# Attention kernel: 64-row products by the low half of G, and both sums with x behind them

### Which function is being tuned?

```python
# x: (8, 4096, 512) float32; D = 64
h = layernorm(x)
Q, K, V = h @ wq.T, h @ wk.T, h @ wv.T            # (8, 4096, 64) each
energy  = einsum('bnd,bne->bde', K, V)            # no softmax: linear attention
context = einsum('bnd,bde->bne', Q, energy) * sqrt(3 / D)
x = x + einsum('bnd,ed->bne', context, wo)        # the sum with x
x = x + moe(layernorm(x), gate_w, experts)        # sinkhorn routing; not touched here
```

### Which lines change?

In steps 18 to 127, except those with s % 16 == 1, the product by g_lo takes 64 rows only: the high rows of Q. The Q of a pair's second tile is kept with its low part above its high part, so that its high rows are rows 64 to 127, while the first tile's are rows 0 to 63. Both g_lo products then stand at the end of the step's second half, one after the other. (Low part of Q times g_lo is left out.) VectorE's order in these steps, ScalarE's order of the squares, and the order of the three weights change too; ScalarE copies the second tile's Q once more in every step.

```diff
-        qkv = sb("qkv", [P, 2, 2, 3, 2, D], F16)
+        qkv = sb("qkv", [P, 2, 4 * 3 + 1, D], F16)
...
+        def high_and_low(s):
+            u = qkv[:, s % 2, 0:4 * 3].rearrange("p (n a) d -> p n a d", a=2)
+            return u[:, :, 0, :], u[:, :, 1, :]
+        def one_row(s, i, m):
+            n = 2 * (3 * i + m) + (i == 1 and m == 2)
+            return qkv[:, s % 2, n:n + 2].rearrange("p a d -> p (a d)")
+        def in_halves(s):
+            return s < NPAIR and s >= LAG and s % PB != 1
...
-            for m, w in enumerate((wq, wk, wv)):
+            for m, w in enumerate((wk, wv, wq)):
...
 # ScalarE
             def qkv_high(s):
                 act.wait_ge(s_qkv, s + 1)
-                nc.scalar.activation(qkv[:, s % 2, :, :, 0, :].rearrange("p t m d -> p (t m) d"),
+                nc.scalar.activation(high_and_low(s)[0],
                                      p_qkv[s % 2][:, QKV0:QKV0 + 6 * D].rearrange("p (m d) -> p m d", m=6),
                                      ACT.Copy, scale=SQ / (SY * SW))
+                nc.scalar.activation(qkv[:, s % 2, 4 * 3], p_qkv[s % 2][:, QKV0 + 5 * D:QKV0 + 6 * D],
+                                     ACT.Copy, scale=SQ / (SY * SW))
...
-                if a2:
+                if in_halves(s - 1):
+                    square(m - 1, 1)
+                if a2 and not in_halves(s):
                     square(m, 0)
...
                 if a2:
-                    square(m, 1)
+                    square(m, 0 if in_halves(s) else 1)
...
 # VectorE
+                if in_halves(s):
+                    if s + 1 < NPAIR:
+                        rest(s + 1, 0)
+                    if s + 3 < NPAIR:
+                        x_stats(s + 3, 0)
+                    add(m, 0)
+                    qkv_rest(s)
+                    if s + 1 < NPAIR:
+                        rest(s + 1, 1)
+                    add(m, 1)
+                    if s + 3 < NPAIR:
+                        x_stats(s + 3, 1)
+                        x_moments(s + 3)
+                    continue
...
 # TensorE
+            def attend_high(m, i):
+                if m > 0:
+                    pe.wait_ge(s_x1, 2 * m + i - 1)
+                nc.tensor.matmul(p_out[i][:, :], qT[:, m % RING, i], g_hi[:, m // PB % 2, 0:E], start=True, stop=False)
+            def attend_low(m):
+                for i in range(2):
+                    r = slice(i * D, (i + 1) * D)
+                    nc.tensor.matmul(p_out[i][:, :], qT[r, m % RING, i], g_lo[r, m // PB % 2, 0:E],
+                                     start=False, stop=True).then_inc(s_o, 1)
...
-                    if a2:
+                    if in_halves(s):
+                        attend_high(m, i)
+                        if i == 1:
+                            attend_low(m)
+                    elif a2:
                         attend(m, i)
```

More of the change, by code:

```diff
@@ L871, in qkv_rest @@
                 dve.wait_ge(s_lg, s + 1)
-                nc.vector.scalar_tensor_tensor(qkv[:, s % 2, :, :, 1, :].rearrange("p t m d -> p (t m) d"),
+                nc.vector.scalar_tensor_tensor(high_and_low(s)[1],
                                                p_qkv[s % 2][:, QKV0:QKV0 + 6 * D].rearrange("p (m d) -> p m d", m=6),
-                                               SQ / (SY * SW), qkv[:, s % 2, :, :, 0, :].rearrange("p t m d -> p (t m) d"),
+                                               SQ / (SY * SW), high_and_low(s)[0],
                                                ALU.mult, ALU.subtract).then_inc(s_ql, 1)
@@ L1378, in energy_and_qT @@
                 for i in range(2):
-                    ins = nc.tensor.transpose(p_qT16[:, i * P:(i + 1) * P], qkv[:, q % 2, i, 0].rearrange("p a d -> p (a d)"),
-                                              ident16[:, :])
+                    ins = nc.tensor.transpose(p_qT16[:, i * P:(i + 1) * P], one_row(q, i, 2), ident16[:, :])
                 ins.then_inc(s_qt, 1)
@@ L1384, in energy_and_qT @@
                 for i in range(2):
-                    ins = nc.tensor.matmul(p_en[:, 0:P], qkv[:, q % 2, i, 2].rearrange("p a d -> p (a d)"),
-                                           qkv[:, q % 2, i, 1].rearrange("p a d -> p (a d)"), start=first and i == 0,
+                    ins = nc.tensor.matmul(p_en[:, 0:P], one_row(q, i, 1), one_row(q, i, 0), start=first and i == 0,
                                            stop=last and i == 1)
```

### What did one profiled run look like?

One profiled execution on the slowest core, in us unless ns is written; L12 is line 12 of the kernel. 1 busy time (PEld: TensorE's weight loads), 2 busy tenths in 40 slices (PEclk: granted clock), 3 DMA queues, 4 the chain that ended last, 5 costly groups with the idle time before them and its releaser, 6 DMA issues.

```text
span 1148.2 us, 26217 instructions
## 1 busy us (share of the span) xinstructions
PE 966.7 (84%) x7780; PEld 706.1 (61%) x7781; DVE 978.8 (85%) x2167; ACT 727.1 (63%) x1832; POOL 757.8 (66%) x1257
## 2 busy tenths in 40 slices
PE   7999999999999999999857742232689999999994
PEld 6988888888888888888623321112545555555552
DVE  5999999999999999999877777788867777777773
ACT  3557777777777777777774355514656565656552
POOL 7876679798787987879659950000056666676664
PEclk9999999999999999999987775566979999999998
DMA  5546767677676777767483100000045555455541
GB/s 183 154 136 232 251 227 251 229 242 255 229 250 229 249 240 238 245 233 245 191 328 130 62 1 0 0 0 0 10 138 169 166 168 165 161 172 169 169 147 41
DMA packets 59323, 192.44 MB, mean 168 GB/s; under 512 B 10462, under 2 KB 10462, under 8 KB 59232
## 3 DMA queue, kind: packets, MB, share of 16 engines
q1 hardware_dynamic: 42912, 143.30, 37.3%
q0 software_dynamic: 16320, 47.98, 12.8%
HBM read 103.43 MB, written 93.32 MB: 171 GB/s over the span
## 4 chain that ended last, share of the span: by engine, by line
DVE 45%; PE 25%; issue 12%; POOL 11%; ACT 4%; POOLq 1%; DMA 1%; SPq 0%; DVEq 0%; ACTq 0%
DVE y_pair L868 10%; DVE stats L858 10%; DVE big L879 10%; DVE qkv L872 4%; POOL big L583 3%; POOL qT L548 2%; POOL qT L539 2%; PE bank L1531 2%; PE q_banks L1554 2%; PE q_banks L1553 2%; PE q_banks L1555 2%; PE bank L1555 2%; PE bank L1554 2%; PE bank L1553 2%; DVE mvx L863 2%
## 5 line engine op out<-in xcount | busy, mean ns | idle before, releaser
L1334 PE MATMUL q_banks<-w_hi,y_pair 128*128 128x200 f16 x1024 | 257.6, 252 | 4.6 <-DVE g_lo L892 4.0
L1335 PE MATMUL q_banks<-w_lo,y_pair 128*128 128x200 f16 x1024 | 257.5, 251 | 0.0
L1336 PE MATMUL q_banks<-w_hi,y_pair 128*128 128x200 f16 x1024 | 257.4, 251 | 0.0
L583 POOL DMA_INDIRECT big<-out_dram,idx_g x104 | 106.6, 1025 | 174.8 <-ACT idx_g L780 141.8
L646 ACT ACTIVATE squares<-big,mvx 128x512 f16<-128x512 f32 x256 | 186.1, 728 | 51.9 <-DVE big L879 51.5
L427 POOL TENSOR_SCALAR y<-big,nm,rs 128x512 f32<-128x512 f32 x256 | 194.7, 768 | 14.0
L639 ACT ACTIVATE y_pair<-bank 128x512 f16<-128x512 f32 x256 | 152.8, 597 | 78.7 <-PE bank L1320 78.7
L868 DVE TENSOR_TENSOR y_pair<-bank,y_pair 128x512 f16<-128x512 f32 x256 | 174.4, 681 | 9.8 <-ACT y_pair L639 9.7
L858 DVE BATCH_NORM_STATS2 stats<-big 128x6 f32<-128x512 f32 x256 | 174.4, 682 | 0.0
L1320 PE MATMUL bank<-ident,y 128*128 128x128 f32 x1024 | 156.5, 276 | 2.2 <-POOL y L427 1.3
L1320 PEld LDWEIGHTS bank<-ident,y 128*128 128x128 f32 x1024 | 122.7, 141 | 55.7 <-POOL y L427 19.9
(11 more groups left out here) (289 smaller groups left out, 2467.3 us busy)
## 6 DMA issues: line engine op xcount, KB each, us to landing
big<-in_L_attn_x_dram SPq DMA_DIRECT2D x128, 512.0 KB, 4.4
out_dram<-big SPq DMA_DIRECT2D x128, 512.0 KB, 2.9
big<-in_L_ffn_experts_dram SPq DMA_DIRECT2D x8, 1024.0 KB, 5.3
big<-out_dram,idx_g POOLq DMA_INDIRECT x104, 3.4
out_dram<-big,idx_s POOLq DMA_INDIRECT x100, 2.8
big<-in_L_attn_wo_dram SPq DMA_DIRECT2D x2, 128.0 KB, 2.7
big<-in_L_attn_wq_dram SPq DMA_DIRECT2D x1, 128.0 KB, 2.6
big<-in_L_attn_wk_dram SPq DMA_DIRECT2D x1, 128.0 KB, 2.8
```

Source lines behind the costliest of these rows:

```text
L583: pool.indirect_dma_start(xg[:, j], None, rows, bass.IndirectOffsetOnAxis(ap=idx_g[:, j:j + 1], axis=0), bounds_check=B * N - 1, oob_is_er ...
L1334: nc.tensor.matmul(o, y_hi[:, k % 4, f], w_hi[:, c, w], start=c == 0, stop=False)
L1335: nc.tensor.matmul(o, y_hi[:, k % 4, f], w_lo[:, c, w], start=False, stop=False)
L1336: ins = nc.tensor.matmul(o, y_lo[:, k % 4, f], w_hi[:, c, w], start=False, stop=c == CH - 1)
```

### How long did it take before?

| | us |
|---|---|
| median of three runs (1150.77 to 1152.02) | 1152.0 |
| the profiled execution | 1149.96 |
| its span | 1148.2 |
| TensorE (PE) busy | 966.7 |
| VectorE (DVE) busy | 978.8 |
| ScalarE (ACT) busy | 727.1 |
| GpSimd (POOL) busy | 757.8 |

### Faster or slower?

Run time went up by 0.67%.

| | before | after |
|---|---|---|
| median of four runs, us | 1151.38 (1150.59 to 1152.02) | 1158.86 (1157.27 to 1159.78) |
| ratio, 95% interval | | 1.0067 (1.0054 to 1.0080) |
| the profiled execution / its span, us | 1149.96 / 1148.2 | 1158.11 / 1156.4 |

What follows compares the result with a forecast made beforehand. VectorE was taken to set the pace at 4.24 us a step; 0 from TensorE, at most 2 us from fewer waits and 1 us lost gave no measurable change: 1152.5 us, between 1148.5 and 1159.0 us.

Steps and rivals of the forecast that it cites:

- the sum behind the range: Whole kernel: 0 from TensorE, at most 2 us from fewer waits, 1 us lost, giving 1152.5 us.
- VectorE sets the pace at 4.24 us a step: Rewritten steps 18 to 127: VectorE's instructions follow one another with no wait shown, so a step takes 4.24 us.
- VectorE executes the same instructions in another order, and its step stays at 4.24 us: Rewritten steps: reordering VectorE's instructions was claimed to leave its step time unchanged at 4.24 us.
- Loads keep a margin of about 0.1 us at the longest landing, with 0.5 us lost: Loads behind the second sum: margin shrinks from 1.7 to about 0.1 us, mostly holding, 0.5 us lost.
- the way to a slower time: Loads land late, VectorE waits 0.1 us in each of 104 steps, time 1162 us; chance of slower 0.38.
- TensorE is relieved by 0.22 us a step, 23 us in all, of which nothing reaches the end: In 104 steps overlapping 64-row products save TensorE 0.22 us each, 23 us in all, only widening its wait for y.
- ScalarE's extra copy is absorbed, but for 1 us in the first 18 steps: ScalarE's small added copy per step fits in its waits, except perhaps some 1 us lost in the first 18 steps.
- At most 2 us from fewer waits: Whole kernel: the sum's term for gain from fewer waits, at most 2 us.
- The steps that form G keep their order: Once a batch: these steps keep their old order; VectorE's longest wait there totals 4.4 us, six times, 120 to 540 us.

### Why the forecast of no change was wrong

The main cause of the 7.5 us: VectorE's new order asks for GpSimd's y sooner, and where GpSimd is slow there is no room left for that. A pair's path runs from VectorE's moments through GpSimd's normalised y, TensorE's transposes and ScalarE's high part to VectorE's low part one step later. In the kernel before, the first tile's sum (0.57 us) stood in VectorE's order between the moments and both low parts that come after them. The change moved both sums behind the low parts that they had stood ahead of, and so both low parts were due about 0.6 us sooner after the moments, while the path to them did not become shorter in the steps in question.

GpSimd also assembles the routing logits, a piece to a step. Where seven pieces of 1.1 us and more follow one another, once in each batch but the first, its own step takes 4.31 us and more in both kernels, so it falls behind VectorE's 4.24. In the kernel before it came to be 1.2 us late and VectorE hardly waited; in the changed kernel the room ends at 0.7 to 0.9 us, and VectorE has to go at GpSimd's pace. Six steps in each of these batches, 36 in all, go from 4.244 to 4.356 us, 4.0 us together. With the assembling taken out of the loop the six steps were back at 4.25 us. Giving the room back by moving one sum behind the moments (with one more buffer, so that loads stay in time) brought them to 4.244 us too, and the kernel from 1158.6 to 1154.35 us. In the step after one that forms G (each batch's matrix, formed once in 16 steps) the missing sum left VectorE idle for 0.64 us instead of 0.28, another 2.6 us over seven steps; this part is read from the traces, and no run undid it.

The time of 1158.86 us lies inside the range that was stated, 1148.5 to 1159.0 us, 0.14 us below its top. That is luck: the sum behind the range had no term for a wait for y.

Point by point:

- VectorE sets the pace at 4.24 us a step: right. Every step without G that nothing delays takes 4.24 us in both kernels. But that VectorE showed no wait did not mean that it had room: GpSimd was 1.17 us late in the very step that was looked at.
- "VectorE executes the same instructions in another order, and its step stays at 4.24 us": this is the step that failed. The same instructions keep the same sum only while each finds its input ready. The deadline of one input was worked out, the loads; the other input of the step's new first instruction, the transposed y, was not, although GpSimd's y was already named as the late party for TensorE. The 36 steps behind the slow stretches of GpSimd took 4.356 us, and the step after one that forms G 4.934 us where it had been 4.557.
- Loads keep a margin of about 0.1 us at the longest landing, with 0.5 us lost: right in substance. No wait of VectorE for a load is long enough to be listed from 120 to 540 us, and one more buffer took only about 1 us off the loop. With 0.6 us less room (the first statistics of a step put ahead of its first low part) the loads were late for 5.8 us in shown waits, and the time was 1164.67 us.
- Hence the way to a slower time was named wrongly: late loads at 1162 us. With one more buffer alone, which issues each load a step earlier, the time stayed at 1158.60 us, so they are not the cause.
- TensorE is relieved by 0.22 us a step, 23 us in all, of which nothing reaches the end: the second half held, the first was mis-sized. The products took 0.87 us of a step before and 0.85 after, 0.02 us less, and the transposes behind them 0.07 us more. With the old products put back alone the time was 1160.53 us against 1158.86, so they neither brought nor cost much.
- ScalarE's extra copy is absorbed, but for 1 us in the first 18 steps: right in the loop, and the 1 us did not come. With the copy and the new layout alone the time was 1.0005 of the kernel before (0.9995 to 1.0014), and the first 18 steps ended 0.1 us later in its trace.
- At most 2 us from fewer waits: none came. VectorE's listed waits from 120 to 540 us rose from 6.0 to 8.2 us.
- The steps that form G keep their order, so they were taken as untouched: right for the step itself (6.208 us in both), wrong for the step behind it, which is in the new order and meets a late TensorE.

### What carries over to other kernels?

When a saturated engine's order is changed, list for each instruction that moves forward what feeds it, and compare the new distance from the start of that feeding chain with the chain's length, in the busiest steps and not in a typical one. A busy share near 100% does not tell whether an engine is fed just in time: look at how long each input had been ready. An engine off the path whose own step is longer for a while than that of the engine that sets the pace uses up room that no list of waits shows. Work that fills a wait is worth its time where it stands, and moving it costs that time even when no instruction is added.

### What did the runs show of the hardware that was not expected?

Two 64-row products of 512 columns ran fully side by side, and still saved almost nothing. From the last 128-row product to the 64-row pair took 0.31 us (296.88 to 297.19) where 128-row products follow one another in 0.22, and from the pair to the next transposes 0.32 us (297.19 to 297.51): about 0.1 us at each of the two changes of form, which eat nearly all of the 0.22 us saved. The four transposes behind the pair then took 0.50 us where they had taken 0.43, which is more than the rest; why they are longer is open. The Trainium skill, page "TensorEngine Tiling (Array Packing)", section "Tiling Modes", states that changing the tiling mode drains the engine. The trace agrees: the extra 0.1 us stands on both sides of the pair, and not between products of 128 rows.

Short waits of VectorE leave no idle time in these records. The record of one instruction ends 0.08 us after the next has started (402.37 + 0.69 is 403.06, the next starts at 402.98), so a wait shorter than that is not seen as a gap. Four of the six late steps of a batch lose 0.07 to 0.09 us each, with no wait listed, and were found by comparing starts, 4.31 us apart instead of 4.24.
